# Weight casts on GpSimd, four PSUM banks for the down projection, and attn_b copies on ScalarE

### Which function is being tuned?

```python
# attn_a: chunked linear attention, 8 heads of 128
q, k, v = (x @ W.T for W in (Wq, Wk, Wv))
o = chunked_linear_attn(q, k, v)
denom = jnp.maximum(jnp.abs(jnp.sum(q * jnp.cumsum(k, axis=1), axis=-1)), 1.0)
o = rmsnorm(o / denom, norm_w) @ Wo.T
# attn_b: _proj(x, W) = sigmoid(4 * ((x @ W - m) * g * rsqrt(v + eps) + b - 1))
Q = _proj(x, Wq, ...); K = _proj(x, Wk, ...); V = _proj(x, Wv, ...)
delta_t = (1 - Q.mean(-1, keepdims=True)) - swap(1 - K.mean(-1, keepdims=True))
f = 0.9 * jnp.exp(-jnp.abs(delta_t) / 0.5)
A = jnp.where(delta_t < 0, f, -f) + 0.9
y = A @ V @ Wo + bo
# ffn, 1024 -> 4096 -> 1024
h = jax.nn.gelu(x @ w1 + b1, approximate=False) @ w2 + b2
# the layer
x = x + attn_a(layernorm(x)); x = x + ffn(layernorm(x))
x = x + attn_b(layernorm(x)); x = x + ffn(layernorm(x))
```

### Which lines change?

The cast of each weight piece is issued on GpSimd and no more on VectorE. The down projection of the feed-forward phases goes round the PSUM banks 2, 3, 6 and 7, where it alternated between 2 and 3. In attn_b the copies of the Q and K sums and the evictions of V times Wo are done by ScalarE.

```diff
@@ -295,7 +295,7 @@
                           reads=(), writes=(sreg,) + al)
                     off = coff + rc * ncol + cp * pc
                     dst = dtile[:, off: off + pc]
-                    P.op("v", (lambda e, d=dst, s=stg_ap: e.tensor_copy(d, s)),
+                    P.op("p", (lambda e, d=dst, s=stg_ap: e.tensor_copy(d, s)),
                          reads=(sreg,) + al, writes=(f"{reg}@{rc}:{cp}",))
 
 
@@ -665,7 +665,7 @@
             if s + 1 < nsl:
                 fpre(s + 1)
             for doc in range(NCH):
-                pb = 2 + doc % 2
+                pb = (2, 3, 6, 7)[doc % 4]
                 pairs = []
                 for j in range(NJ):
                     lh = AB[:, j * 1024 + doc * 128: j * 1024 + doc * 128 + 128]
@@ -742,8 +742,8 @@
                                sp=(ec == NCH - 1):
                                t.matmul(o, CONF[:, :], q, start=st, stop=sp)),
                          reads=(qreg, "c_onesf", f"PS{psb}"), writes=(f"PS{psb}",))
-            P.op("v", (lambda v, ss=s: v.tensor_copy(SQ[:, ss * T:(ss + 1) * T],
-                                                     PS[2][:, 0:T])),
+            P.op("s", (lambda e, ss=s: e.copy(SQ[:, ss * T:(ss + 1) * T],
+                                              PS[2][:, 0:T])),
                  reads=("PS2",), writes=("sq",) if s == 0 else ("sq#",))
             krow = BIG[0:1, 1024:1024 + T]
             P.op("s", (lambda s_, d=krow: s_.copy(d, PS[3][0:1, 0:T])),
@@ -754,7 +754,7 @@
                               jseg == 0, jseg == T // 128 - 1,
                               PS[3][:, jseg:jseg + 1]))
             MMg(None, pairs, reads=("krow", "c_onef", "PS3"), writes=("PS3",))
-            P.op("v", (lambda v, ss=s: v.tensor_copy(
+            P.op("s", (lambda e, ss=s: e.copy(
                 SKC[:, ss * (T // 128):(ss + 1) * (T // 128)],
                 PS[3][:, 0:T // 128])),
                  reads=("PS3",), writes=("skc",) if s == 0 else ("skc#",))
@@ -794,7 +794,7 @@
                         (f"PS{pb}",), writes=(f"PS{pb}",))
                     tc = s * 4 + t4
                     dstv = AB[:, tc * 1024 + doh * 512: tc * 1024 + (doh + 1) * 512]
-                    P.op("v", (lambda v, d=dstv, pbb=pb: v.tensor_copy(
+                    P.op("s", (lambda e, d=dstv, pbb=pb: e.copy(
                         d, PS[pbb][:, 0:512])),
                          reads=(f"PS{pb}",), writes=("VW",) if (s == 0 and t4 == 0
                                                                and doh == 0)
```

### What did one profiled run look like?

One profiled execution on the slowest core, in us unless ns is written; L12 is line 12 of the kernel. 1 busy time (PEld: TensorE's weight loads), 2 busy tenths in 40 slices (PEclk: granted clock), 3 DMA queues, 4 the chain that ended last, 5 costly groups with the idle time before them and its releaser, 6 DMA issues.

```text
span 6326.9 us, 74047 instructions; the slowest of 8 cores (6286.3 to 6326.9 us)
## 1 busy us (share of the span) xinstructions
PE 4051.9 (64%) x26029; PEld 2509.3 (40%) x26176; DVE 1870.0 (30%) x3638; ACT 1453.7 (23%) x2546; POOL 78.1 (1%) x68
## 2 busy tenths in 40 slices
PE   1667766633788777935666656444444347777789
PEld 0333333322666556722222222111111236666677
DVE  3555555532111111121111112555555321111111
ACT  0111111120222222211222122333333212222221
POOL 0000000000000000000000010000000000000000
PEclk8887877766989888968889889999999679989999
DMA  4000000044000100031000000001000530000000
GB/s 135 27 27 27 27 27 27 14 121 145 28 19 23 28 28 28 21 103 63 14 14 14 14 14 1 27 27 54 27 27 27 165 102 28 28 28 28 28 21 21
DMA packets 137458, 256.73 MB, mean 41 GB/s; under 512 B 5778, under 2 KB 71570, under 8 KB 137106
## 3 DMA queue, kind: packets, MB, share of 16 engines
q1 hardware_dynamic: 137106, 251.99, 12.5%
HBM read 184.86 MB, written 67.11 MB: 40 GB/s over the span
## 4 chain that ended last, share of the span: by engine, by line
PE 48%; DVE 21%; DMA 12%; ACT 11%; issue 6%; POOL 1%; DVEq 1%; ACTq 0%; another core or an unknown queue 0%; SPq 0%; POOLq 0%
PE PS L244 42%; DMA STG<-w 5%; DVE BIG L875 3%; ACT BIG L871 3%; DVE BIG L877 3%; DMA XB<-xBbuf 3%; ACT BIG L868 3%; PE PS L743 2%; PE PS L351 2%; DVE BIG L865 2%; ACT BIG L736 2%; PE PS L355 1%; DVE LNB L638 1%; DVE LNB L634 1%; DVE LNB L640 1%
## 5 line engine op out<-in xcount | busy, mean ns | idle before, releaser
L244 PE MATMUL PS<-BIG,AB 128*128 128x256 bf16 (+2 forms) x10455 | 1464.7, 297 | 861.2 <-DVE BIG L877 468.7
L244 PE MATMUL PS<-LNB,AA 128*128 128x256 bf16 (+1 forms) x10692 | 1600.7, 309 | 510.2 <-DVE AA L298 214.1
L244 PEld LDWEIGHTS PS<-BIG,AB 128*128 128x128 bf16 x10496 | 1022.2, 99 | 1288.5 <-issue 1014.5
L244 PEld LDWEIGHTS PS<-LNB,AA 128*128 128x128 bf16 x10752 | 1028.0, 101 | 1094.5 <-issue 633.2
L662 ACT ACTIVATE BIG<-PS,B1C 128x256 bf16<-128x256 f32 x1024 | 481.9, 473 | 753.0 <-PE PS L244 751.4
L351 PE MATMUL PS<-LNB,CON 128*128 128x256 bf16 (+1 forms) x373 | 155.7, 417 | 411.1 <-DVE LNB L343 411.0
L347 ACT ACTIVATE LNB<-XB 128x256 bf16<-128x256 f32 x256 | 102.8, 414 | 1257.8 <-DMA XB<-xBbuf 1219.5
L634 DVE CAST LNB<-XB 128x256 bf16<-128x256 f32 x256 | 72.3, 293 | 930.9 <-PE PS L244 910.6
L679 DVE SCALAR_TENSOR_TENSOR XB<-PS,B2C,XB 128x256 f32<-128x256 f32 x256 | 123.7, 483 | 677.8 <-PE PS L244 674.6
L875 DVE SCALAR_TENSOR_TENSOR BIG<-SQ,SKC,BIG 128x512 f32<-128x512 f32 x256 | 192.4, 751 | 421.8 <-ACT BIG L871 421.8
L868 ACT ACTIVATE BIG<-BIG 128x512 f32<-128x512 f32 x256 | 161.4, 630 | 652.3 <-DVE BIG L865 652.3
(11 more groups left out here) (85 smaller groups left out, 2548.6 us busy)
## 6 DMA issues: line engine op xcount, KB each, us to landing
STG<-w SPq DMA_DIRECT2D x66, 512.0 KB, 4.5
xBbuf<-XB SPq DMA_DIRECT2D x16, 2048.0 KB, 7.8
XB<-xBbuf SPq DMA_DIRECT2D x32, 1024.0 KB, 5.4
XB<-xCbuf SPq DMA_DIRECT2D x16, 2048.0 KB, 12.7
AB<-w SPq DMA_DIRECT2D x62, 512.0 KB, 4.4
XB<-xT SPq DMA_DIRECT2D x8, 2048.0 KB, 11.1
xCbuf<-XB SPq DMA_DIRECT2D x16, 1024.0 KB, 4.8
outT<-XB SPq DMA_DIRECT2D x16, 1024.0 KB, 4.4
```

Source lines behind the costliest of these rows:

```text
L244: inst = t.matmul(oap if oap is not None else psum_ap, lh, rh, start=st, stop=sp)
```

### How long did it take before?

| | before |
|---|---|
| time, median of 3 runs | 6347.18 us (6332.27 to 6552.89) |
| the profiled execution: time, span | 6328.44 us, 6326.9 us |
| TensorE busy | 4051.9 us, 64% |
| VectorE busy | 1870.0 us, 30% |
| ScalarE busy | 1453.7 us, 23% |
| GpSimd busy | 78.1 us, 1% |
| DMA, mean over the span | 41 GB/s |

### Faster or slower?

Faster: a run takes 0.74% less time than it did.

Against the kernel before, the changed kernel takes 0.9926 of the time, with a 95% interval of 0.991 to 0.9942. Of 6347.18 us that is 6300 us, so 47 us less. Executions in which the cores of a die had a lower granted TensorE clock (under 0.85) are left out of every ratio, and such dies out of every mean; of the profiles, die 0 of the changed kernel had such a clock, and both dies with the casts alone and with the old order of waits, so those are read only for stretches that matmuls don't set.

What follows compares the result with a forecast made beforehand. Bounds: TensorE's stop at the third output block, waiting for VectorE's evictions, and weight loads limited by two staging slots. Terms -62 + 42 + 8 - 5 = -17 us gave 6330 us, with 6270 to 6405 for 8 in 10.

Steps and rivals of the forecast that it cites:

- 62 us saved by the banks: Feed-forward down projection: four banks remove TensorE's 2.05 us stop at the third output block, 30 x 2.05 = 62 us.
- 50 us lost by the casts: Weight loads: slower GpSimd casts on about 168 of 192 pieces cost 42 us, plus some 8 us for handing over.
- 5 us saved by the copies: attn_b: qk_sums copies fit ScalarE's idle time; moving VW evictions takes at most 0.69 us off 7 slices, 5 us.
- the estimated 1.2: Weight loads: a one-input GpSimd cast of 1024 columns takes 1.2 us, 0.5 more than now.
- The rule that half of the excess counts for each piece: Weight loads with two staging slots: half of the cast's extra 0.5 us counts per piece, 168 x 0.25 = 42 us.
- eight pieces: attn_b's weight load: 8 pieces are on the path, as matmuls cover the others.
- The 8 us for handing over: Weight casts moved to GpSimd: some 8 us added for the handing over.
- The strongest way to a slower kernel: Weight loads: GpSimd's cast costs 2.4 us, 1.7 more than now, 168 x 0.85 = 143 us; time then 6423 us.

Runs made afterwards that it cites:

- the old order of waits: Changed kernel with line 875 again waiting on VectorE's own semaphore first and ScalarE's last; ratio to the kernel before 0.9871 (0.977 to 0.9972).

### Why was the prediction right in direction and too small?

The forecast was 17 us less, as the sum of 62 us saved by the banks, 50 us lost by the casts and 5 us saved by the copies; 47 us less were measured. The time lies in the range, and the direction is right, but each of the three terms was off. The banks saved more and the casts lost less than forecast, and the copies cost time instead of saving it, so part of the errors cancelled; that is luck.

The main cause of the outcome is that the down projection of the feed-forward phases goes round four PSUM banks. TensorE stood still at the third output block of a slice because VectorE, which empties the banks, has the next slice's normalising work ahead of it; with four banks it goes on. With the banks alone changed the kernel took 0.9852 (0.9801 to 0.9904) of the time before, about twice the gain of the whole change, and TensorE's 30 waits on the evictions, 61.5 us in all, were gone.

**Banks, forecast 62 us.** The mechanism was right, the size too small. The step took the wait of 2.05 us that the timeline prints as the whole price of the stop. The waits do come to 61.5 us, but the down projections of the 32 slices became 74.7 us shorter with the banks alone (978.5 to 903.8 us, means of all cores). A stop costs 0.16 us beside its wait: one slice went from 30.51 to 28.11 us, with a wait of 2.24 us. And behind 4 to 9 of the stops, by core, the granted TensorE clock was low for a while (0.52 over 3.5 us in one slice, after a stop of 2.05 us), so that some 16 matmuls started 0.213 us apart instead of 0.109 and the slice lost another 1.65 us. Why these stops and not the others is not shown. The banks alone brought 84 us in the mean span of a core, with an error of about 3, and 94 us by the ratio; beyond the 75 us there are somewhat shorter token transfers between store and layer norm in the first feed-forward phase, whose cause was not found.

**Casts, forecast 50 us.** The cast took 1.04 us on GpSimd, not the estimated 1.2, so the excess was 0.35 us instead of 0.5. The Trainium skill, GPSIMD Engine Reference, section Engine selection, says that GpSimd is about two times slower for two inputs and roughly at line rate for one. The trace agrees on two inputs, with 1.26 against 0.69 us for the operation at line 380; for one input it has 1.04 against 0.69 us, so the cast is 1.5 times as long, and the measurement decides. The rule that half of the excess counts for each piece held in attn_a, where 32 pieces cost 4.5 to 5.7 us, 0.14 to 0.18 each. In the feed-forward phases it did not: the 512 KB transfers landed after 4.2 us instead of 4.5 and 4.6, and a load became 1.5 us longer as the mean of all profiles, less than it varies between profiles with the casts on one engine. The step took the transfer for a fixed price, and with a staging slot refilled later it was shorter. In attn_b the forecast counted eight pieces and missed that GpSimd has its own half of the layer norm in its queue ahead of the first cast, which set this cast back by 9 us. The 8 us for handing over stood on no row, and no run shows such a term; that they are about the size of this delay is luck. With the casts alone moved the kernel took 0.9987 of the time, which is no difference beyond the error, and with them moved back in the changed kernel the ratio stayed (0.9923 against 0.9926), while the mean span fell by 14 us. The forecast of 50 us was too high by either; what gave back the cost seen in attn_a and attn_b stays open.

**Copies, forecast 5 us saved.** The Q, K and V part became 7 to 9 us shorter, as forecast in kind. The step that failed is the one that was left out: that moving a copy to another engine leaves the code behind it as it is. The operation at line 875 reads the copied sums, and as they now came from ScalarE, the program put its wait on ScalarE's semaphore ahead of the one on VectorE's own. The late signal is ScalarE's; the other had long been given, but is now looked at only after it. That adds 0.07 us in each of 256 rounds of a closed chain, 17 to 18 us of the 21 by which the second part of attn_b became longer (999 to 1020.5 us). With the two waits put back in order it took 1003 us, and in the kernel before with nothing changed but their order 1016.5 us. The other 3 to 4 us are not explained. So the copies cost some 12 to 14 us in place of saving 5; with them alone moved the mean span was 15 us longer, with an error of about 7.

**The other side.** The strongest way to a slower kernel was a cast of 2.4 us and a time of 6423 us. It did not come: the cast takes 1.04 us.

### What carries over to other kernels?

When a matmul's output bank is emptied by an engine that has other work queued ahead, count how many output blocks TensorE gets through in that time, and give it one bank for each that it begins. Here the first eviction ends 8.9 us after the first matmul, at 3.49 us a block, so by these rows three banks would have done; only four were tried. A stop can cost more than the wait that is printed. Before a producer is moved to another engine, look at its consumers in closed chains: among several waits of one instruction the late one should stand last. A copy or cast moved to an idle engine can still stand behind that engine's own work.

### What did the runs show of the hardware?

- A semaphore wait that is already satisfied is not free when it stands behind the late one: line 875 started 0.89 instead of 0.82 us after the start of line 871, and its part of the kernel was 17 to 18 us longer, in both directions of the test.
- TensorE had run at the full granted clock (1.00) before stops of 2.04 to 2.52 us, and behind 4 to 9 of 28 such stops, by core, the clock was low (0.52 over 3.5 us in one of them, matmuls 0.213 us apart instead of 0.109), which cost about 1.65 us. With the stops gone no down projection had such matmuls, other than the first of each feed-forward phase, which waits for its weights.
- A 512 KB weight transfer of the feed-forward loads landed after a median of 4.0 to 4.5 us, mostly 4.2, by core in the three profiles with the casts on GpSimd, where each cast holds its staging slot 0.35 us longer, and after 4.2 to 4.7 us, mostly 4.4 or 4.5, in the five with the casts on VectorE, so that most of a slower cast was hidden there. In attn_a's load it was not.
- The same token transfer between two feed-forward slices (store, load, first cast) took 10.0 to 11.4 us by core in one profile of the kernel before, which over 12 slices is 17 of the 23 us by which the first feed-forward phase varies between cores.
